# Unmasked attentions: the first bank's probabilities are split by GpSimd, per pair of blocks, and used last

### What is the reference?

```python
q = q.reshape(B, T, H, HD) * HD ** (-0.5)
k = k.reshape(B, T, H, HD)
v = v.reshape(B, T, H, HD)
att = jax.nn.softmax(jnp.einsum('bthd,bshd->bhts', q, k), axis=-1)
o = jnp.einsum('bhts,bshd->bthd', att, v).reshape(B, T, D)
```

### What does the change do?

For the unmasked attentions ScalarE copies the first bank unrounded into a float32 buffer of 504 columns, two of them in turn at the start of F, which the queries of the first two heads have left. Once both blocks of a pair have been copied, GpSimd makes hi and lo of all 504 columns, in two instructions, at fixed places between its other work. VectorE makes lo of the second and third bank only. The scores of block n + 2 wait for ScalarE's copy in the first bank, and for VectorE in the other two. The values take the chunks 2 to 9 first, and chunks 0 and 1, GpSimd's, last. One semaphore of an earlier stage is merged with another.

```diff
+        def raw_top(m):
+
+            return F[0:P, 504 * (m % 2):504 * (m % 2) + 504]
...
+            def probs_top(K, m):
+
+                eng.wait_ge(A.hi, K.run(2 * m + 1, 0))
+                hi, lo = (probs(K, m, p, 0, 504) for p in range(2))
+                eng.tensor_copy(hi, raw_top(m)).then_inc(A.top, 1)
+                eng.wait_ge(A.top, K.tops0 + 2 * m + 1)
+                eng.tensor_tensor(lo, raw_top(m), hi.bitcast(F32), ALU.subtract).then_inc(A.top, 1)
+                eng.wait_ge(A.top, K.tops0 + 2 * m + 2)
...
             def cut_heads(K):
                 for hp in range(H // 2):
                     for b in range(2):
+                        now = 2 * hp + b - 1
+                        tops(K, now, 0)
...
+                            if part == 1:
+                                tops(K, now, 1)
                         hi_part(KS[b][0:64, :], KS[b][0:64, :].bitcast(F32)).then_inc(A.cut, 1)
+                        tops(K, now, 2)
...
-                    if hp:
-                        if hp == 1:
-                            eng.wait_ge(w_used, UNIT[("qo", "ut", "uc")[K.turn]])
-                        spread(K, hp - 1)
+                        tops(K, now, 3)
+                        if hp and b:
+                            if hp == 1:
+                                eng.wait_ge(w_used, UNIT[("qo", "ut", "uc")[K.turn]])
+                            spread(K, hp - 1)
+                        tops(K, now, 4)
                 u = UNIT[("qo", "ut", "uc")[K.turn]]
                 cut_units(u, u + ahead(K))
+                tops(K, H - 1, 0)
                 cut_outputs(K)
+                tops(K, H - 1, 4)
...
-                            if n >= 2:
-                                eng.wait_ge(A.lo, K.run(n - 2, bank))
+                            if n >= 2 and bank == 0 and not K.causal:
+                                eng.wait_ge(A.hi, K.run(n - 2, bank))
+                            elif n >= 2:
+                                eng.wait_ge(A.lo, K.lo(n - 2, bank))
...
+                    if c == 0 and not K.causal:
+                        eng.wait_ge(A.top, K.tops0 + 2 * m + 2)
...
-                        eng.activation(probs_run(K, n, 0, part, lo, hi),
+                        to = probs_run(K, n, 0, part, lo, hi)
+                        if bank == 0 and not K.causal:
+                            to = (raw_top(m).rearrange("p (c s t) -> p c s t", s=2, t=P + 1)
+                                  [:, :, n % 2, 0:P])
+                        eng.activation(to,
...
-                    for bank, part, lo, hi in K.runs[n % K.S]:
+                    for bank, part, lo, hi in K.los[n % K.S]:
```

More of the change, by code:

```diff
@@ L119, in __init__ @@
         self.groups0 = (0, H * HG, H * HG + H * 3)[turn]
-        self.runs0 = 0
+        self.los = [[r for r in runs if causal or r[0]] for runs in self.runs]
+        self.lo_cum = [sum(len(r) for r in self.los[:k]) for k in range(self.S + 1)]
+        self.runs0 = self.los0 = 0
+        self.tops0 = (0, 0, 2 * H * HG)[turn]
         self.cuts0 = 13 * H * turn
@@ L126, in after @@
         self.runs0 = other.runs0 + H * other.cum[-1]
+        self.los0 = other.los0 + H * other.lo_cum[-1]
         return self
@@ L162, in run, with lo @@
         return self.runs0 + n // self.S * self.cum[-1] + self.cum[n % self.S] + upto
+    def lo(self, n, bank):
+        upto = sum(1 for r in self.los[n % self.S] if r[0] <= bank)
+        return self.los0 + n // self.S * self.lo_cum[-1] + self.lo_cum[n % self.S] + upto
     def group(self, m):
@@ L186, in chunks @@
         for at, (pair, offset, count) in enumerate(self.pairs_of(m)):
-            for c in range(count):
+            order = list(range(count)) if self.causal else list(range(2, count)) + [0, 1]
+            for c in order:
                 s = 1 if self.causal and c == count - 1 else 0
-                found.append((c, offset + 252 * c + 126 * s, 252 * at + 126 * s, 252 - 126 * s, c == 0, c == count - 1))
+                found.append((c, offset + 252 * c + 126 * s, 252 * at + 126 * s, 252 - 126 * s,
+                              c == order[0], c == order[-1]))
         return found
@@ L408, in gnn_ffn_program @@
               dict(g="ps a v", qk="a", v="ps v", u="a v t", uc="ps v", m1="a v t", m2="ps a v").items()}
-        A = Sems(sem, "att", "qin0 qin1 cut scores negmax exp tr hi lo pv inv ihi ilo bc bot post norm")
+        A = Sems(sem, "att", "qin0 qin1 cut scores negmax exp tr hi lo top pv inv ihi ilo bc bot post norm")
         KS_, KT_, KC_ = Attn(0, False), Attn(1, True), Attn(2, False)
@@ L413, in gnn_ffn_program @@
         ag = [Sems(sem, f"agg{n}", names) for n, names in enumerate(("hi lo pe cnt dv", "hi lo pe dv"))]
-        e = Sems(sem, "edge", "in_ lk tr mm mmd mmi base flags ev")
+        e = Sems(sem, "edge", "in_ lk tr mm mmd base flags ev")
         key_ready, lo_sq, lo_ready, oh_used, at_zero, at_added = (
@@ L487, in _ @@
             for m in range(2):
-                eng.dma_start(dbc[:, m, 0:EC], mm_d[m:m + 1, :].to_broadcast([P, EC])).then_inc(e.mmi, 16)
+                eng.dma_start(dbc[:, m, 0:EC], mm_d[m:m + 1, :].to_broadcast([P, EC])).then_inc(e.mmd, 16)
             eng.wait_ge(ln0.tr, 1)
@@ L691, in cut_outputs, with tops @@
                                       ).then_inc(S.lo, 1)
+                    tops(K, H - 1, *((1,), (2, 3))[k])
+            def probs_top(K, m):
[5 more added lines that the diff above has]
+                eng.wait_ge(A.top, K.tops0 + 2 * m + 2)
+            def tops(K, head, *which):
+                if not K.causal and head >= 0:
+                    for g in which:
+                        probs_top(K, head * HG + g)
             def cut_heads(K):
@@ L1111, in values @@
                     last = 2 * m + 1 if not K.causal else h * K.S + min(2 * (m % 3) + 1, K.S - 1)
-                    eng.wait_ge(A.lo, K.run(last, 2))
+                    eng.wait_ge(A.lo, K.lo(last, 2))
                     if m >= 2:
@@ L1322, in attend @@
                 exponentials(0)
+                if not K.causal:
+                    eng.wait_ge(A.qin0, K.qin0 + 64)
+                    eng.wait_ge(A.qin1, K.qin0 + 64)
                 for n in range(K.N + 2):
@@ L1589, in _ @@
                 eng.tensor_scalar(lo_b[:, :, :, u], lo4[:, :, EA:EG], -1.0, None, ALU.mult).then_inc(e.base, 1)
-            eng.wait_ge(e.mmi, 32)
+            eng.wait_ge(e.mmd, 48)
             four = dbc.rearrange("p m (g c) -> p m g c", c=EG)
```

### What did one profiled run look like?

The page is one execution under the profiler, slowest core; times in us unless marked ns, Lnnn a source line. Parts: engine busy times, 40 slices in busy tenths (PEclk is TensorE's granted clock), DMA queues, the critical chain, the costliest instruction groups (busy, mean ns, idle before and its releaser), DMA issues.

```text
span 1688.2 us, 26367 instructions
## 1 busy us (share of the span) xinstructions
PE 1587.5 (94%) x9714; PEld 1348.0 (80%) x9714; DVE 1127.2 (67%) x1809; ACT 877.8 (52%) x1735; POOL 737.1 (44%) x607
## 2 busy tenths in 40 slices
PE   3888999699999999999999999999999998899997
PEld 2567877588788888888789997878888887678876
DVE  7998727631888988840388884078898887843422
ACT  6994314320788878731277772168888883300100
POOL 3020222235446446143668774453645575632330
PEclk9999999799999999999999999999999999899999
DMA  4000021433111112051223313302111210111111
GB/s 102 20 26 2 26 80 40 135 129 68 31 31 32 31 32 62 3 223 35 61 62 62 74 68 109 76 3 60 31 32 31 68 56 20 38 38 32 43 37 61
DMA packets 36812, 91.62 MB, mean 54 GB/s; under 512 B 6547, under 2 KB 9065, under 8 KB 36052
## 3 DMA queue, kind: packets, MB, share of 16 engines
q1 hardware_dynamic: 36689, 89.99, 19.9%
HBM read 45.40 MB, written 13.86 MB: 35 GB/s over the span
## 4 chain that ended last, share of the span: by engine, by line
PE 80%; DVE 8%; ACT 5%; issue 3%; POOL 2%; DMA 1%; DVEq 0%; SPq 0%; ACTq 0%; POOLq 0%
PE ps L1122 14%; PE ps L1103 13%; PE ps L783 11%; PE ps L784 11%; PE ps L785 11%; PE ps L1088 8%; PE ps L1089 7%; PE ps L1138 1%; ACT F L1402 1%; ACT F L1297 1%; ACT F L1411 1%; PE ps L1047 1%; PE ps L1048 1%; PE ps L982 1%; PE ps L988 1%
## 5 line engine op out<-in xcount | busy, mean ns | idle before, releaser
L1310 ACT ACTIVATE R<-ps 125x500 fp32r<-125x500 f32 (+3 forms) x632 | 291.8, 508 | 145.9 <-PE ps L1103 144.4
L1922 DVE TENSOR_REDUCE TB<-ps 125x1 f32<-125x1250 f32 (+4 forms) x240 | 299.5, 1263 | 81.8 <-PE ps L1089 56.3
L618 POOL TENSOR_TENSOR w_hi<-w_raw,zero 128x512 fp32r<-128x512 f32 x92 | 106.2, 1154 | 529.8 <-PE ps L785 290.1
L1931 DVE TENSOR_TENSOR R<-ps,R 125x500 fp32r<-125x500 f32 (+3 forms) x632 | 324.1, 569 | 11.6 <-ACT R L1310 11.6
L1297 ACT ACTIVATE F<-ps,TB 125x1250 f32<-125x1250 f32 (+4 forms) x240 | 276.1, 1157 | 90.0 <-DVE TB L1922 90.0
L1122 PE MATMUL ps<-R 125*128 125x252 f32 (+1 forms) x2080 | 288.8, 286 | 2.3 <-DVE F L1974 2.3
L1103 PE MATMUL ps<-ident,F 125*125 125x125 f32 x2040 | 259.9, 275 | 8.4 <-ACT F L1297 7.4
L1122 PEld LDWEIGHTS ps<-R 125*128 125x128 f32 x2080 | 256.0, 189 | 2.6 <-DVE R L1931 1.6
L1103 PEld LDWEIGHTS ps<-ident,F 125*125 125x125 f32 x2040 | 239.4, 189 | 11.8 <-ACT F L1297 11.4
L1088 PE MATMUL ps<-R 128*125 128x512 f32 (+5 forms) x624 | 240.2, 386 | 4.8 <-DVE R L1931 3.7
L618 POOL TENSOR_TENSOR R<-R,zero 128x1250 fp32r<-128x1250 f32 (+1 forms) x48 | 108.9, 2269 | 262.7 <-DMA R<-F 258.4
(11 more groups left out here) (215 smaller groups left out, 2395.2 us busy)
## 6 DMA issues: line engine op xcount, KB each, us to landing
R<-F SPq DMA_DIRECT2D x96, 312.5 KB, 5.2
w_raw<-in_weights SPq DMA_DIRECT2D x88, 256.0 KB, 2.7
F<-in_weights SPq DMA_DIRECT2D x3, 1024.0 KB, 8.9
x_d<-F SPq DMA_DIRECT2D x10, 250.0 KB
zt_d<-F SPq DMA_DIRECT2D x1, 2500.0 KB, 14.4
F<-zt_d SPq DMA_DIRECT2D x1, 2500.0 KB, 8.9
xt_d<-F SPq DMA_DIRECT2D x4, 625.0 KB, 3.0
qc_d<-F SPq DMA_DIRECT2D x4, 625.0 KB, 6.2
```

Of the source, the lines that this page charges most:

```text
L618: return eng.tensor_tensor(to, a, zero[0:to.shape[0], :].to_broadcast(list(to.shape)), ALU.add)
L1310: eng.activation(probs_run(K, n, 0, part, lo, hi), ps[0:P, 3 * (n % 2) + bank, P * (lo - j0):P * (hi - j0)] .rearrange("p (c t) -> p c t", ...
L1922: ins = eng.tensor_reduce(out=ngm[0:P, 2 * (n % 2) + part:2 * (n % 2) + part + 1], in_=flat(n % 2)[0:P, at:at + P * blocks], op=ALU.max, a ...
L1931: eng.tensor_tensor(probs_run(K, n, 1, part, lo, hi), ps[0:P, 3 * (n % 2) + bank, P * (lo - j0):P * (hi - j0)] .rearrange("p (c t) -> p c ...
```

### How fast was the old version?

| what | before |
|---|---|
| median of 3 runs | 1692.17 us |
| the profiled execution: its time, its span | 1689.98 us, 1688.2 us |
| busy in the whole span: TensorE, VectorE, ScalarE, GpSimd | 1587.5, 1127.2, 877.8, 737.1 us |
| busy from 1200 to 1280 us, inside the third attention: TensorE, VectorE, ScalarE, GpSimd | 80.00, 71.40, 64.69, 38.61 us |
| TensorE's granted clock in that stretch | 1.00 |
| weight loads of the scores (L1088), 1050 to 1400 us: idle ahead of them, of that until VectorE's remainder (L1931) | 35.0, 33.0 us |

### What was predicted before the run?

With the first bank's remainder out of the ring, TensorE should set the pace; 136 blocks gain 0.09 us each, 12 us in all, giving 1680 us, between 1669 and 1691 us in 8 cases of 10.

### Did it help?

The kernel now needs 0.52% more time.

The changed kernel took 1700.17 us (median of 5 runs, 1697.82 to 1700.7), the one before 1691.81 us in the runs beside it (1687.98 to 1693.07): a ratio of 1.0052, 95% interval 1.0041 to 1.0064. It is slower by 8.4 us, although both attentions became faster.

What follows compares the result with a forecast made beforehand.

Steps and rivals of the forecast that it cites:

- The ring: First and third attention: scores, VectorE's row maximum, its three remainders, next scores; holds 0.12 us of a block's 3.5 us.
- 136 blocks: Blocks of the first and third attention without a broadcast, expected to gain: 136 x 0.12 = 16 us at most.
- ScalarE's chain: Copies, exponential, transposes in each block; leaves little room below 3.4 us, so 0.09 us taken: 12 us.
- GpSimd's room inside the heads: Per head of 35 us, pairs add 11 us to 16 to 17 us; about 8 us from ScalarE's copy to matmul.
- The way to the slower side: GpSimd's fixed order makes pairs late; TensorE stands 1 to 2 us in 16 heads, ending near 1705 us; slower 0.10.
- the spread of the inverses and the last head's output cuts: GpSimd's other work between the pairs, where the forecast called its timing tightest; no size given.

### Why was the prediction wrong?

The forecast was 1680 us, 12 us faster; measured were 1700.17 us, 8.4 us slower.

**The main cause.** GpSimd's work runs in its program's order, and behind the third attention that order puts 33 us of residual rows (nine row blocks, each normalised and given its bias), and behind them two units of the weights that the next product needs. The change makes GpSimd's last work for the attention, the last pair of blocks, wait for the last block, so the rows began at 1382.40 us instead of 1371.64 us, while TensorE came to the product 14.0 us earlier. TensorE then stood 24.7 us for the weights, where it had stood 0.9 us. The kernel before with nothing but its rows held back to ScalarE's last copy went from 1690.27 to 1713.89 us, with a TensorE wait of 21.6 us; the changed kernel with its rows cut to 2 of 512 columns took 1673.88 us, and the kernel before with the same short rows 1690.81 us. So the change gains 16.9 us when the rows are out of the way, and the rows behind the last pair take back 25.5 us (from 17.1 us below the kernel before in those runs to 8.4 us above it). Those are medians of two sets of runs; in the profiled executions the stretch from the product's first matmul to the end grew from 288.9 to 312.3 us, by 23.3 us.

The Trainium skill, "TensorE: Matmul & The Clock Gate", in its opening table, calls the queues of ScalarE, VectorE and GpSimd strict FIFO. This trace agrees: the loads of the raw weights were issued by 1355.6 us and landed 11.2 to 13.7 us after their issue, and GpSimd took them up at 1415.39 us, right behind the last of its nine rows.

**The ring was read rightly, and its size was on the small side.** The forecast took 0.12 us per block out of the ring of scores, row maximum, remainders and next scores, and lowered that to 0.09 us in 136 blocks because ScalarE's chain might bind next, 12 us in all. Measured were 8.0 us in each attention, 16.0 us in both, which is 0.118 us in each of the 136 blocks without a broadcast. ScalarE's chain held none of it back.

**GpSimd's room inside the heads was read rightly.** The forecast gave a pair 2.2 us and GpSimd some 8 us to make it. A pair's two instructions took 0.61 and 1.28 us, and TensorE's waits name no pair anywhere in the two attentions. The way to the slower side that the forecast named, pairs late once or twice per head, did not happen; that its 1705 us lies near the measured time is chance.

**The step that failed** is the sum's silence on what stands behind the last pair in GpSimd's program. The forecast looked at what comes between the pairs, the spread of the inverses and the last head's output cuts, and asked whether the pairs would be late for TensorE. It did not ask what the pairs make late: the residual rows and the weights behind them, 10.8 us later on the clock. Before the change GpSimd stood idle 7.6 us ahead of its second output cut, then ran without a gap into rows that ended 0.7 us ahead of the broadcast which frees the weights' buffer. So this chain had no room for a later start, nor for an attention that ends earlier: had GpSimd's rows only kept their old clock time, a product that begins 14.0 us earlier would have found its weights an estimated 13 us late (14.0 less the 0.7 us of slack). No run has that case; by the estimate the missing slack alone would have used up nearly all the gain, and the later start of the rows made it a loss.

### What carries over to other kernels?

When work goes to an engine that is half idle, its share of busy time says whether the work fits, and the end of the stage says whether it costs. Read what that engine does after the last piece, when it used to start it, and how long before its consumer it used to finish: a slack of 0.7 us behind a 32 us run of other work decided the outcome here. Reordering helps only if every later consumer on that engine is looked at too; with two of the residual rows ahead of the weights and eight behind them the wait moved to the next consumer, VectorE's remainder for the MLP, TensorE stood 21.2 us, and the changed kernel took 1695.56 us. A speed-up upstream needs the same question, since it brings all these consumers forward.

### What did the runs show of the hardware?

TensorE's clock fell during the long wait, which cost little beyond it. Three stretches of the changed kernel, with busy time by engine, the granted clock, the DMA share and GB/s:

```profile
1390.00:1400.00 10.00, 3.22 (x16) 2.29 (x15) 5.17 (x6) 2.68 (x4) 9.83 (x6) 0.78 0.00 0
1400.00:1410.00 10.00, 0.00 (x0) 0.00 (x0) 0.00 (x0) 0.00 (x0) 9.75 (x7) 0.50 0.00 0
1410.00:1420.00 10.00, 2.09 (x5) 1.72 (x6) 0.00 (x0) 0.00 (x0) 9.68 (x8) 0.50 0.00 0
```

While only GpSimd worked the granted clock fell to 0.50, the lower of its two levels (1.2 of 2.4 GHz), and it was still there when TensorE resumed. TensorE's timeline of the changed kernel:

```profile
1417.91 0.76 PE L823 MATMUL ps<-w_hi,R 128*125 128x512 f32 x1 [24.69 <-POOL w_lo L648]
1418.47 0.63 PE L824 MATMUL ps<-w_hi,R 128*125 128x512 f32 x1
1418.90 0.63 PE L825 MATMUL ps<-w_lo,R 128*125 128x512 f32 x1
...
1423.31 0.39 PE L824 MATMUL ps<-w_hi,R 128*125 128x512 f32 x1
1423.54 0.40 PE L825 MATMUL ps<-w_lo,R 128*125 128x512 f32 x1
```

The first matmuls start 0.43 us apart (1418.47 to 1418.90), the later ones 0.23 us (1423.31 to 1423.54); over the first dozen that is an estimated 2.4 us. But the kernel before had such a stretch in the same product, behind a wait of 2.1 us:

```profile
1423.05 0.61 PE L783 MATMUL ps<-w_hi,R 128*125 128x512 f32 x1 [2.09 <-DVE F L2057]
1423.46 0.63 PE L784 MATMUL ps<-w_hi,R 128*125 128x512 f32 x1
1423.88 0.63 PE L785 MATMUL ps<-w_lo,R 128*125 128x512 f32 x1
```

Nine of its matmuls ran some 0.43 us apart (1423.05 to 1426.80), an estimated 1.8 us, so the lower clock accounts for about 0.6 us of the difference. The Trainium skill, "TensorE: Matmul & The Clock Gate", "What's actually happening", tells of the same two levels, with the lower one as the state of an idle array. The trace agrees: the granted clock was 0.50 from 1400 to 1410 us, where TensorE ran no matmul.

Two things on GpSimd were not expected. Its instruction with two per-partition operands (subtract, multiply) on 125 x 512 took 2.08 us where the plain addition of a tensor on the same tile took 1.26 us, which is what makes the rows so long; VectorE's instruction of the same form on the same shape (L2117) took a mean of 0.65 us. And 147 us more of GpSimd's busy time (737.1 to 884.3 us) and 53 us less of VectorE's (1127.2 to 1074.3 us) say nothing of the outcome: the result hung on when GpSimd began its rows and how soon TensorE needed what stands behind them.
